# Graph network kernel: every second mixed tile of layers three and four crossed by DMA transposes

**Trace summary.** The page is one execution under the profiler, slowest core; times in us unless marked ns, Lnnn a source line. Parts: engine busy times, 40 slices in busy tenths (PEclk is TensorE's granted clock), DMA queues, the critical chain, the costliest instruction groups (busy, mean ns, idle before and its releaser), DMA issues.

```text
span 2124.1 us, 34652 instructions
## 1 busy us (share of the span) xinstructions
PE 2078.3 (98%) x12749; PEld 1292.0 (61%) x12749; DVE 1416.2 (67%) x3210; ACT 921.3 (43%) x1289; POOL 913.4 (43%) x1106
## 2 busy tenths in 40 slices
PE   7999999999999999999999999999999999999997
PEld 4666666656666666666566666666666556656664
DVE  8989754344777788777877676565566647865552
ACT  4444454443545554443445554333344433334331
POOL 3222158724333321265544555443346622437662
PEclk9999999999999999999999999999999999999999
DMA  5998999995999989998787766566789837766552
GB/s 184 234 223 199 220 211 175 170 191 165 224 227 228 244 228 228 224 228 205 261 304 246 216 192 188 181 245 220 268 322 328 245 104 232 233 224 216 194 194 102
DMA packets 342287, 463.14 MB, mean 218 GB/s; under 512 B 238067, under 2 KB 238265, under 8 KB 341990
## 3 DMA queue, kind: packets, MB, share of 16 engines
q1 hardware_dynamic: 301750, 288.23, 53.2%
q0 software_dynamic: 40368, 172.69, 26.8%
HBM read 235.03 MB, written 179.98 MB: 195 GB/s over the span
## 4 chain that ended last, share of the span: by engine, by line
PE 88%; DVE 5%; DMA 3%; issue 2%; POOL 1%; ACT 1%; SPq 0%; POOLq 0%; DVEq 0%; ACTq 0%
PE ps_h L1168 68%; PE ps_h L1192 11%; PE ps_z L1128 4%; PE ps_e L1271 1%; PE ps_e L1272 1%; PE ps_e L1261 1%; PE ps_e L1262 1%; DMA row_in_wide<-rows,pos_agg 1%; DVE bn L1358 1%; DMA row_x<-in_x,perm_x 1%; DMA res<-x_rows 0%; DVE z_lo L1424 0%; DMA edge_mem<-rows,sorted_dst_i 0%; DVE pre L1380 0%; DVE pre L1384 0%
## 5 line engine op out<-in xcount | busy, mean ns | idle before, releaser
L1168 PE MATMUL ps_h<-w_hi,x_keep 128*128 128x384 f16 x2808 | 582.0, 326 | 2.2 <-issue 2.2
L1168 PEld LDWEIGHTS ps_h<-w_hi,x_keep 128*128 128x128 f16 x2808 | 273.5, 98 | 178.3 <-issue 3.4
L1168 PE MATMUL ps_h<-w_hi,z_hi 128*128 128x384 f16 x1452 | 356.0, 327 | 0.4 <-DVE w_lo L1348 0.4
L1168 PE MATMUL ps_h<-w_lo,z_hi 128*128 128x384 f16 x1452 | 355.8, 327 | 0.0
L1168 PE MATMUL ps_h<-w_hi,z_lo 128*128 128x384 f16 x1452 | 355.4, 327 | 0.0
L1168 PE MATMUL ps_h<-w_lo,x_keep 128*128 128x384 f16 x1404 | 342.9, 326 | 0.0
L984 ACT ACTIVATE row_wide<-ps_h,grow 128x768 f32<-128x768 f32 x159 | 142.9, 899 | 363.3 <-PE ps_h L1168 361.9
L1424 DVE TENSOR_TENSOR z_lo<-ps_z,z_hi 128x768 f16<-128x768 f32 x121 | 115.4, 953 | 200.5 <-ACT z_hi L997 199.9
L799 POOL TENSOR_SCALAR veps<-mv 128x1 f32<-128x1 f32 x158 | 48.0, 304 | 449.0 <-DVE mv L1361 446.2
L1168 PEld LDWEIGHTS ps_h<-w_lo,z_hi 128*128 128x128 f16 x1452 | 142.5, 98 | 94.8 <-issue 1.4
L1168 PEld LDWEIGHTS ps_h<-w_hi,z_lo 128*128 128x128 f16 x1452 | 142.4, 98 | 94.6 <-issue 1.0
(11 more groups left out here) (268 smaller groups left out, 3638.6 us busy)
## 6 DMA issues: line engine op xcount, KB each, us to landing
rows<-row_wide SPq DMA_DIRECT2D x159, 384.0 KB
rows<-row_wide SPq DMA_DIRECT2D x40, 385.5 KB
row_in_wide<-in_x SPq DMA_DIRECT2D x40, 384.0 KB, 4.2
row_in_wide<-rows SPq DMA_DIRECT2D x40, 384.0 KB, 4.9
x_rows<-pre SPq DMA_DIRECT2D x40, 384.0 KB, 4.5
res<-x_rows SPq DMA_DIRECT2D x40, 384.0 KB, 4.8
pure_rows<-row_wide SPq DMA_DIRECT2D x39, 384.0 KB
row_in_wide<-pure_rows SPq DMA_DIRECT2D x39, 384.0 KB, 5.2
```

The costliest lines, as they stand in the source:

```text
L1168: last = nc.tensor.matmul(ps_h[s][:, a, 0:HALF], zp[:, c, :], wp[:, c, a * HALF:(a + 1) * HALF], start=(c == 0 and zp is zh and wp is hi), ...
```

**Old kernel.**

- time, median of 3 runs: 2132.59 us (2122.58 to 2132.97)
- profiled execution: 2125.84 us, span 2124.1 us
- PE busy: 2078.3 us (98%)
- DVE busy: 1416.2 us (67%)
- ACT busy: 921.3 us (43%)
- POOL busy: 913.4 us (43%)
- mean granted TensorE clock: 0.997

**Computes.**

```python
h = jnp.maximum(_layernorm(x, axis=-1), 0.0)
x = x + _L0_gnn_ref(h, edge_index, ...)      # two gat_conv, relu between
h = jnp.maximum(_layernorm(x, axis=-1), 0.0)
x = x + _L1_gnn_ref(h, W1, b1, W2, b2, edge_index)   # two gcn_conv, relu between

def gat_conv(x, src, dst, W, att_src, att_dst, bias, num_nodes):
    h = x @ W
    e = leaky_relu((h @ att_src)[src] + (h @ att_dst)[dst], 0.2)
    alpha = softmax of e over the edges of each dst
    return segment_sum(alpha[:, None] * h[src], dst) + bias

def gcn_conv(x, W, b, src, dst, n_nodes):
    h = x @ W
    deg = segment_sum(ones, dst); dinv = rsqrt(deg)
    return segment_sum(h[src] * (dinv[src] * dinv[dst])[:, None], dst) + b
```

**Patch.** Mixed tiles with g from 212 to 227 and from 272 to 285 are loaded, prepared and turned one window earlier, and those of them with even g (212 to 226 and 272 to 284, fifteen tiles) are crossed. They use the three buffers for halves of the chain, and as columns the kept rows' slots 3 to 5. Waits are added: SyncE waits with the first transpose until the kept rows of that slot have been used and the last such tile's products are done, and VectorE waits likewise before it writes kept rows there.

```diff
--- before.py
+++ after.py
@@ -60,8 +60,8 @@
         if self.chain:
             self.early, self.crossed = False, layer == 3 and batch in BATCHES_CROSSED
         else:
-            self.early = layer == 1 and g >= FIRST_CROSSED or layer == 2 and g >= BESIDE_CROSSED
-            self.crossed = self.early and (g not in TURNED_BETWEEN if layer == 1 else g >= SECOND_CROSSED or g % 2 == 0)
+            self.early = layer == 1 and g >= FIRST_CROSSED or layer == 2 and g >= BESIDE_CROSSED or g in MIXED_EARLY
+            self.crossed = self.early and (g not in TURNED_BETWEEN if layer == 1 else layer == 2 and g >= SECOND_CROSSED or g % 2 == 0)
             turn_at = turn_at if turn_at is not None else g - 2 if self.early else g - 1
         self.turn_at = turn_at
         self.half_at = self.turn_at + 1 - part if self.chain else self.turn_at - 1
@@ -78,6 +78,7 @@
 THREE = 3
 BATCHES_CROSSED = (1, 2, 3, 4, 6, 7)
 KEEP = 6
+MIXED_EARLY = (*range(212, 228), *range(272, 286))
 
 
 def order_of_tiles(NT, PURE, FREE, batches):
@@ -160,11 +161,12 @@
             t.k = number(t, "k")
         if t.crossed:
             t.xn = next_of("crossed") - 1
-            if not t.chain:
+            if t.layer < 3:
                 t.half_slot, t.cross_slot = t.xn % 3, t.xn % KEEP
             else:
                 t.half_slot = 3 + (next_of("chained") - 1) % 3
                 t.cross_slot = KEEP + t.half_slot - 3
+            t.z_slot = t.cross_slot if t.layer < 3 else t.half_slot
             t.half_ago = half_users.get(t.half_slot)
             half_users[t.half_slot] = t
             t.cross_count = next_of("cross", t.cross_slot)
@@ -251,7 +253,7 @@
     MASKS = ORDER + 3
     assert ORDERED + 3 < NT - 4
     BATCHES = (PURE // THREE - 8, 3, 5)
-    assert PURE % THREE == 0
+    assert PURE % THREE == 0 and (NT, FREE, PURE) == (79, 59, 39)
     GATS = (1, 2)
 
     T, Q, begin = order_of_tiles(NT, PURE, FREE, BATCHES)
@@ -615,6 +617,13 @@
                 if t.chain:
                     wait(sp, stripe_ready, t.batch * KC)
                     to = z3_hi[:, t.part]
+                elif t.layer > 2:
+                    kept = [p for p in T[:t.g] if p.layer == 4 and p.chain and p.of.c % KEEP == t.z_slot]
+                    sp.wait_ge(x1_used, kept[-1].r + 1)
+                    ago = [p for p in T[:t.g] if p.crossed and not p.chain and p.layer > 2 and p.z_slot == t.z_slot]
+                    if ago:
+                        sp.wait_ge(h_ready, ago[-1].hr + 1)
+                    to = z_cross[t.z_slot][:, 0:KC, :]
                 else:
                     if t.xn >= KEEP:
                         sp.wait_ge(h_ready, crossed_tiles[t.xn - KEEP].hr + 1)
@@ -624,7 +633,7 @@
             def cross_rest(t):
                 s = t.cross_slot
                 sp.wait_ge(rest_ready, t.xn + 1)
-                to = z3_lo[:, t.part] if t.chain else z_cross[s][:, KC:2 * KC, :]
+                to = z3_lo[:, t.part] if t.chain else z_cross[t.z_slot][:, KC:2 * KC, :]
                 sp.dma_start_transpose(to, z_half[t.half_slot][:, D:2 * D]).then_inc(rest_crossed[s], 16)
 
             def load(t):
@@ -1150,7 +1159,7 @@
                     k = t.cross_slot
                     pe.wait_ge(half_crossed[k], t.cross_count * 16)
                     pe.wait_ge(rest_crossed[k], t.cross_count * 16)
-                    zh, zl = z_cross[k][:, 0:KC, :], z_cross[k][:, KC:2 * KC, :]
+                    zh, zl = z_cross[t.z_slot][:, 0:KC, :], z_cross[t.z_slot][:, KC:2 * KC, :]
                 elif t.chain:
                     zh, zl = (b[:, :, t.part * P:(t.part + 1) * P] for b in (z4_hi, z4_lo))
                 else:
@@ -1377,6 +1386,8 @@
                     wait(dve, x1_stored[t.zs], t.x1_before * 16)
                 elif t.c < KEEP:
                     dve.wait_ge(h_ready, begin["3"])
+                elif crossed := [p for p in Q[:t.pn] if p.crossed and not p.chain and p.layer > 2 and p.z_slot == t.c % KEEP]:
+                    dve.wait_ge(h_ready, crossed[-1].hr + 1)
                 V.tensor_tensor(to[:, :], row_in[t.in_slot][:, :], row_x[t.x % 2][:, :], ALU.add).then_inc(in_used, 1)
                 dve.wait_ge(in_used, t.k + 1)
                 if t.x == 0:
```

**Predicted.** The prediction took TensorE to set the pace where the change acts: fifteen crossed tiles at 0.65 us save 9.75 us, other effects counted as nil, so 2132.6 - 9.75 gives about 2122.8 us, range 2114 to 2131.

**Effect.** Change in run time: -0.27%.

The change took 2123.05 us (median of 16 runs, 2120.39 to 2130.26) against 2130.11 us for the kernel before, run beside it (16 runs, 2122.58 to 2134.66). The ratio is 0.9973 with a 95% interval from 0.9961 to 0.9985: faster by 0.27%, some 5.75 us of 2130.11 with an interval from 3.2 to 8.3 us, where 9.75 us (a ratio of 0.9954) had been summed. The two medians are 7.06 us apart, and 2123.05 us lies next to the forecast of 2122.8 us only because the kernel before came out 2.5 us faster in 16 runs than the 2132.59 us from which the forecast was subtracted.

The account below looks back on a forecast made before the run.

Parts of the forecast that it names:

- a crossed tile saves 0.65 us on TensorE: Third layer's mixed tiles: a tile crossed by DMA drops its six transposes from TensorE, 6.50 - 5.85 = 0.65 us.
- all 9.75 us lie on a path without slack elsewhere: Third and fourth layers: fifteen crossed tiles save 15 x 0.65 = 9.75 us, with the added work lying beside TensorE's path.
- The term of 5.2 us for the third layer: Third layer's share of the saving: eight crossed tiles at 0.65 us each, 5.2 us.
- the added DMA work costs nothing: Changed tiles: crossing hardly holds TensorE up, as with 117 tiles already crossed, 2.2 us idle before 2,808 products.
- two tiles are prepared in one window at the entry: Start of each stretch: one window more of lead makes two tiles be prepared in one window, beside TensorE's path.
- the way to a slower kernel: Fourth layer: transposes lengthen gathers, seven crossed tiles each wait 2.9 us, 20 us against 9.75 saved, 2143 us; chance 0.08 slower by over 0.5%.
- one of the fourth layer's two long waits may go: Fourth layer: one of TensorE's two waits for VectorE, some 2.6 us, may go; slower gathers may offset it; counted as nil.

Follow-up runs that it names:

- the gathers issued ahead: The change, with GpSimd issuing third-layer mixed tiles' gathers from tile 214 one window earlier, before the norm factors: 1.0017 of the kernel before; with small transposes too, 0.995.

**Why the prediction was right in its direction and wrong in its sum.**

The main cause: the sixteen DMA transposes that the change adds to the third layer's stretch (tiles 208 to 228) delay the row gathers on the same DMA engines, and the gathers feed a loop that had hardly any slack. TensorE stopped at the entry of the stretch, 18.42 us for two tiles in place of 12.35 us, so this stretch gives back all that TensorE saves there. With the transposes cut to a sixth of their columns and all other work, waits and orders unchanged, the stop was gone and the stretch took 125.57 us; with whole transposes it took 132.06 us, before the change 130.10 us. Each of these is one profiled execution; over all runs the kernel took 0.9948 [0.9931, 0.9966] of the time before with small transposes and 0.9973 [0.9961, 0.9985] with whole ones.

- *Right: a crossed tile saves 0.65 us on TensorE.* Where nothing else waited, tiles followed at 5.85 and 6.50 us by turns, and the 90 transposes are gone from the page (852 to 762).
- *Wrong: all 9.75 us lie on a path without slack elsewhere.* This is the step that failed. That TensorE was busy all 130.00 of 130.00 us in the third layer's stretch says that it set the pace at 6.50 us a tile, not that the rest could go faster. Two tiles now need 12.35 us on TensorE; the loop of gather, three passes on VectorE, norm factors on GpSimd and the next gather behind them took 11.95 to 13.38 us in the profile after, 12.68 us on average, and could not make up a late gather. With small transposes it took 12.71 us on average, so the larger part of the loss is the one stop and not the loop's pace. The term of 5.2 us for the third layer was mis-sized: with the third layer's tiles alone crossed the kernel took 1.0016 [1.0003, 1.003] of the time before, a loss of some 3.4 us.
- *Wrong: the added DMA work costs nothing, as 117 tiles of layers one and two are crossed with 2.2 us of idle time.* The third layer's mixed tiles each need two gathers and store their rows twice besides (the sums for the residual, and the product). The packets on the DMA engines took 0.66 of the stretch before and 0.87 after. Gathers that landed in about 5 us took 11.35 to 12.17 us where the stretch begins, in the three profiles that begin it at tile 212 with whole transposes and the gathers in their old order; with small transposes 7.23 us.
- *Half seen: two tiles are prepared in one window at the entry.* The prediction named it and priced it at nothing. Together with the late gather it cost 3.81 to 6.33 us there; with small transposes nothing, and in the fourth layer nothing. So the double window alone makes no delay. With the stretch begun at tile 208, where there is no double window, the entry did not stop, but the loop's turns took 13.21 to 13.90 us and the stretch 130.90 us all the same.
- *Misplaced: the way to a slower kernel.* The prediction had the transposes lengthen the gathers and cost a wait of 2.9 us at each of the fourth layer's seven crossed tiles. They did lengthen gathers, but in the third layer, and the loss stood mostly at one place; the fourth layer gained.
- *Undersized: one of the fourth layer's two long waits may go, worth 2.6 us, but gathers may give it back.* Both went. With the fourth layer's tiles alone crossed the kernel took 0.9963 [0.9946, 0.998], some 7.9 us less, and the stretch 7.78 us less: 7 x 0.65 = 4.55 us for the transposes, 1.7 us of waits (5.4 to 3.7 us), and the rest is about the 1.7 us that TensorE lost before at the lower clock behind the longer wait.

So a loss of some 3.4 us in the third layer (counted as a gain of 5.2 us) and a gain of some 7.9 us in the fourth (counted as 4.55 us) make about 4.5 us, and the whole change measured 5.75 us with an interval from 3.2 to 8.3 us. That the median of 2123.05 us lay so close to the forecast was luck: two errors that went against each other, and a kernel before that is 2.5 us faster in more runs. What stays open is why, in some executions, everything on the DMA engines lands two to four times later. With the gathers issued ahead, the executions spread over 27.4 us with whole transposes and over 9.2 us with small ones, so it goes with the transposes' size; what in the engines does it is not shown.

**What to carry to other kernels.**

A stretch in which TensorE is always busy has slack only as large as the next loop allows: before a saving is counted in full, follow the loading loop around once (gather, compute, buffer free, next gather) and compare it with the new pace, not with the old one. When work goes from a compute engine to the DMA engines, price it by what else is in flight in that stretch and who waits for it, not by another stretch where it was free. Changes that act in two stretches are best timed one at a time; here half of this one was a loss.

**What the runs showed of the hardware.**

A hold of the DMA engines is not always a matter of bytes. In the profile after, while the gather of the entry was outstanding (1385.61 us, 11.85 us long), the engines moved 47 GB/s from 1392 to 1396 us (us, then PE, PEld, DVE, ACT and POOL busy, granted clock, DMA share, GB/s):

```profile
1386.00:1392.00 6.00, 6.00 (x41) 3.90 (x40) 3.36 (x6) 2.16 (x3) 2.19 (x2) 1.00 1.45 243
1392.00:1396.00 4.00, 3.84 (x24) 2.10 (x22) 0.99 (x3) 2.06 (x3) 3.01 (x5) 1.00 0.45 47
1396.00:1400.00 4.00, 2.27 (x14) 1.40 (x15) 1.51 (x2) 0.78 (x1) 0.00 (x0) 1.00 0.98 386
```

The share counts a packet's whole time where the packet begins, so the 1.45 and the 0.45 belong together, and the engines were not idle: in the trace's packet records fifteen packets of the gathers, some 6 KB each, begin from 1390.46 to 1392.86 us and take 2.9 to 4.2 us, where those of 6,168 B took 0.40 us on average from 1376 to 1508 us. What held them is not shown.

The transposes move small packets: those under 512 B rose from 238,067 to 262,067, which is 800 for each of 30 transposes. From 1376 to 1508 us the 12,288 packets of 256 B took 0.17 of the engines' time for 3.1 of 32.8 MB, 8.9 GB/s in a packet where those of 3,072 B reached 23 GB/s. The Trainium skill, on the page "DMA: Bandwidth & Descriptors", section "Specifications", says that a transfer reaches line rate only from 512 B on. The trace agrees, with 8.9 against 23 GB/s, though the hold itself isn't shown to come from that.

Tiny operations on GpSimd grew longer where VectorE subtracted in SBUF. In the profile after, VectorE begins at 1401.64 us the subtraction of a crossed tile, 0.95 us long with both operands in SBUF, and the norm factors beside it take

```profile
1401.81 0.84 POOL L808 TENSOR_SCALAR veps<-mv 128x1 f32<-128x1 f32 x1 [5.93 <-DVE mv L1370]
1402.73 1.27 POOL L810 TENSOR_TENSOR rstd<-veps,half_neg 128x1 f32<-128x1 f32 x1
1404.10 0.59 POOL L812 TENSOR_SCALAR nmr<-mv,rstd 128x1 f32<-128x1 f32 x1
```

In the kernel before, the subtraction of a turned tile reads PSUM and came only after them, at 1404.57 us:

```profile
1402.28 0.19 POOL L799 TENSOR_SCALAR veps<-mv 128x1 f32<-128x1 f32 x1 [2.84 <-DVE mv L1361]
1402.55 0.57 POOL L801 TENSOR_TENSOR rstd<-veps,half_neg 128x1 f32<-128x1 f32 x1
1403.22 0.26 POOL L803 TENSOR_SCALAR nmr<-mv,rstd 128x1 f32<-128x1 f32 x1
```

The first of these ends as the subtraction does, the second lies beside VectorE's next sum of two SBUF operands, and the three together take 2.70 in place of 1.02 us, which the loop has to carry. The Trainium skill, "SBUF — State Buffer", section "SBUF: two separate sides", states that a VectorE operation with two SBUF inputs and a GpSimd operation that reads SBUF lock each other out of a shared port for the whole instruction. The trace agrees, 0.84 against 0.19 us. No run here took this part away alone, so its share of the loop is not separated; the kernel with small transposes keeps these subtractions and had no stop.

After its 2.12 us stop at 1405.86 us TensorE did not come back at full speed: the granted clock from 1406 to 1412 us was 0.72, pairs of matmuls began 0.60 to 0.64 us apart until 1409.55 us, the level of 1.2 GHz, and 0.325 us apart, that of 2.4 GHz, from there on. The six turns before them took 1.17 in place of 0.65 us. Together with the four slower pairs that is some 1.7 us on top of the stop itself. The kernel before lost about as much behind its wait of 2.89 us in the fourth layer, with a granted clock of 0.83 from 1880 to 1890 us.
